# Low halves of six tables formed on TensorE, later ids broadcast by transfer, and the last steps reordered, in a DLRM interaction kernel

## What was changed

- `form_lo`: for the first six tables TensorE multiplies the raw table by the identity (fp32) and the high half by the negative identity (fp32r) and adds both in PSUM; ScalarE copies the sum to `hot_lo`. VectorE no longer subtracts for these six, and ScalarE no longer copies the high half to PSUM. Each `form_lo` stands in TensorE's order ahead of the pick before its own.
- The ids of all picks from the seventh on come by a DMA that broadcasts an int16 row over 125 partitions into a ring of three. The row numbers that they are compared with are copied to PSUM once. Only the first six picks still have a `spread_ids`.
- The transfers of the last four tables and of the weights are issued at other steps.
- The last steps are reordered: three turns of the last tile go ahead of the second half-gram of the tile before, and one first-layer unit goes behind the last tile's first half-gram, with the second half-gram between its two halves ("last halves apart").

```diff
-            rows = turns(NT - 2)
-            steps = rows[:2] + [("hidden2", c, 0)] + rows[2:] + [("gram", NT - 2, 0), ("y", c, 0), ("gram", NT - 2, 1)]
-            rows = turns(NT - 1)
-            steps += rows[:3] + [("hidden1", c + 1, 0)] + rows[3:] + [("hidden1", c + 1, 1)]
-            steps += [("gram", NT - 1, 0), ("gram", NT - 1, 1)]
+            rows, next_rows = turns(NT - 2), turns(NT - 1)
+            steps = rows[:2] + [("hidden2", c, 0)] + rows[2:] + [("gram", NT - 2, 0), ("y", c, 0)]
+            steps += next_rows[:3] + [("gram", NT - 2, 1), ("hidden1", c + 1, 0)] + next_rows[3:]
+            steps += [("gram", NT - 1, 0), ("gram", NT - 1, 1), ("hidden1", c + 1, 1)]
...
+        INSIDE = {("hidden1", LAST - 2, 1): ("gram", NT - 1, 1)}
...
+            def load_ids(p):
+
+                if p >= NFIRST + IDS_RING:
+                    sp.wait_ge(onehot_ready, sum(len(PARTS[a]) for a in range(p - IDS_RING + 1)))
+                cols = len(PICKS[p][2]) * P
+                sp.dma_start(hot_idx[:, p % IDS_RING, 0:cols],
+                             hot_ids[p:p + 1, 0:cols].to_broadcast([HP, cols])).then_inc(hot_ids_in[p % IDS_RING], 16)
...
-            for k in range(NHOT):
-                if RAW_AT[k] in RAW_AT[:k]:
-                    sp.wait_ge(lo_ready, max(i for i in range(k) if RAW_AT[i] == RAW_AT[k]) + 1)
+            for k in range(NFIRST):
                 load_table(k)
-                if k == 4:
-                    load_bottom(0)
+            load_bottom(0)
+            for p in range(NFIRST, NFIRST + IDS_RING):
+                sp.wait_ge(lo_ready, p - NFIRST + 2)
+                load_ids(p)
+            for k in range(NFIRST, NHOT - 1):
+                sp.wait_ge(lo_ready, max([i for i in range(k) if RAW_AT[i] == RAW_AT[k]] + [2]) + 1)
+                load_table(k)
             load_bottom(1)
...
+                elif kind == "pick" and x >= NFIRST:
+                    if x + IDS_RING < NPICK:
+                        load_ids(x + IDS_RING)
+                    if x == FIRST_PICK[-3] - 1:
+                        sp.wait_ge(lo_later, max(i for i in range(NHOT - 1) if RAW_AT[i] == RAW_AT[-1]) + 1 - NFIRST)
+                        load_table(NHOT - 1)
+                    if x == FIRST_PICK[-1]:
+                        load_weights()
...
-                dve.wait_ge(spread_done, p + 1)
+                if p < NFIRST:
+                    dve.wait_ge(spread_done, p + 1)
+                    ids_of, rows_of = idsP[0:HP, p % 2, 0:cols], rowid[CUT[n]]
+                else:
+                    dve.wait_ge(hot_ids_in[p % IDS_RING], 16 * ((p - NFIRST) // IDS_RING + 1))
+                    ids_of, rows_of = hot_idx[:, p % IDS_RING, 0:cols], rowidP[CUT[n]]
...
+            def make_lo(k):
+
+                n = LOADED[k]
+                act.wait_ge(lo_formed, k + 1)
+                nc.scalar.copy(hot_lo[n][:].rearrange("p c d -> p (c d)"),
+                               workP[0:HP, :, :].rearrange("p b n -> p (b n)")[:, 0:CUT[n] * P]).then_inc(lo_ready, 1)
...
+                if t > 0 and g == 0:
+                    act.wait_ge(work_full, WORK[("gram", t - 1, 1)] + 1)
...
+            def form_lo(k):
+
+                n = LOADED[k]
+                pe.wait_ge(hi_ready, k + 1)
+                if k > 0:
+                    pe.wait_ge(lo_ready, k)
+                hi = hot_hi[n][:].rearrange("p c d -> p (c d)")
+                for at in range(0, CUT[n] * P, 512):
+                    cols = slice(at, min(at + 512, CUT[n] * P))
+                    acc = workP[0:HP, at // 512, 0:cols.stop - at]
+                    nc.tensor.matmul(acc, ident[0:HP, 0:HP], raw[k][:, cols], start=True, stop=False)
+                    last = nc.tensor.matmul(acc, minusR, hi[:, cols], start=False, stop=True)
+                last.then_inc(lo_formed, 1)
...
-                if p + 2 < NPICK:
+                if p + 2 < NFIRST:
                     spread_ids(p + 2)
...
                 for k in range(2):
+                    if k == 1 and step in INSIDE:
+                        gram_unit(INSIDE[step][1], INSIDE[step][2])
...
+            form_lo(0)
             for step in STEPS:
                 kind, x, y = step
                 if kind == "pick":
+                    if x + 1 < NFIRST:
+                        form_lo(x + 1)
                     pick(x)
```

More of the change, by code:

```diff
@@ L60 @@
 NPICK = len(PICKS)
+NFIRST = len(FIRST)
+IDS_RING = 3
 FIRST_PICK = [next(p for p, b in enumerate(PICKS) if b[0] == n) for n in LOADED]
@@ L101, in columns_of, with dlrm_tower @@
     return [P * t + G * q + g for q in range(Q) for t in CHUNKS[c] for g in range(G)]
-def dlrm_tower(nc, bottom, ids, hot_ids, tables, w1, b1, w2, b2, w3, scratch, out):
+def dlrm_tower(nc, bottom, ids, first_ids, hot_ids, tables, w1, b1, w2, b2, w3, scratch, out):
     F32 = mybir.dt.float32
     F32R = mybir.dt.float32r
+    I16 = mybir.dt.int16
     I32 = mybir.dt.int32
@@ L125, in dlrm_tower @@
         hot_lo = [sb(f"hot_lo_{n}", [HP, CUT[n], P], F32R) for n in range(NHOT)]
-        hot_idf = sb("hot_idf", [P, RING * P], F32R)
+        hot_idx = sb("hot_idx", [HP, IDS_RING, RING * P], I16)
         onehot = sb("onehot", [HP, 3, 4, RING * P], F32R)
@@ L142, in dlrm_tower @@
         ident = sb("ident", [P, P])
-        identR = sb("identR", [P, P], F32R)
         emb_flat = embT[0:HP, :, :].rearrange("p b f -> p (b f)")
@@ L152, in dlrm_tower @@
         raw = [RAW[RAW_AT[k]][:, 0:CUT[n] * P] for k, n in enumerate(LOADED)]
-        hot_int = zT[0:NPICK, 0:2, :].rearrange("p c n -> p (c n)").bitcast(I32)
+        hot_int = zT[0:NFIRST, 0:2, :].rearrange("p c n -> p (c n)").bitcast(I32)
+        hot_idf = hot_lo[1][0:NFIRST, 0:4, :].rearrange("p c d -> p (c d)")
+        identR = hot_lo[1][0:NFIRST, 4, :]
+        minusR = hot_lo[1][0:HP, 5, 0:HP]
         featP = psum("featP", [P, 3, 512])
         idsP = psum("idsP", [P, 2, 512])
+        rowidP = {c: idsP[0:HP, 0, 16 * k:16 * k + c] for k, c in enumerate(sorted(set(CUT)))}
         workP = psum("workP", [P, 3, 512])
         ids_in = sem("ids_in")
-        hot_ids_in = sem("hot_ids_in")
+        first_ids_in = sem("first_ids_in")
+        hot_ids_in = [sem(f"hot_ids_in_{b}") for b in range(IDS_RING)]
         table_in = [sem(f"table_in_{s}") for s in sorted(set(RAW_AT))]
@@ L166, in dlrm_tower @@
         rowid_ready = sem("rowid_ready")
-        idf_zero = sem("idf_zero")
+        rowid_shown = sem("rowid_shown")
         consts_ready = sem("consts_ready")
         hi_ready = sem("hi_ready")
-        hi_shown = sem("hi_shown")
+        lo_formed = sem("lo_formed")
         lo_ready = sem("lo_ready")
+        lo_later = sem("lo_later")
         rows_in = [sem(f"rows_in_{s}") for s in range(ROWS_RING)]
@@ L294, in _ @@
             sp.dma_start(idx_all[:], ids).then_inc(ids_in, 16)
-            sp.dma_start(hot_int, hot_ids).then_inc(hot_ids_in, 16)
+            sp.dma_start(hot_int, first_ids).then_inc(first_ids_in, 16)
+            def load_ids(p):
[4 more added lines that the diff above has]
+                             hot_ids[p:p + 1, 0:cols].to_broadcast([HP, cols])).then_inc(hot_ids_in[p % IDS_RING], 16)
             def load_bottom(c):
@@ L306, in load_table, with load_weights @@
                         table_in[sorted(set(RAW_AT)).index(RAW_AT[k])], 16)
-            for k in range(NHOT):
-                if RAW_AT[k] in RAW_AT[:k]:
-                    sp.wait_ge(lo_ready, max(i for i in range(k) if RAW_AT[i] == RAW_AT[k]) + 1)
-                load_table(k)
-                if k == 4:
-                    load_bottom(0)
-            load_bottom(1)
[L315 to L319, removed]
+            def load_weights():
+                sp.wait_ge(lo_later, NHOT - NFIRST)
+                sp.dma_start(w1_sb[:], w1.rearrange("(c p) n -> p c n", p=P)).then_inc(weights_in, 16)
+                sp.dma_start(w2_sb[:], w2.rearrange("(c p) n -> p c n", p=P)).then_inc(weights_in, 16)
+                for dst, src in ((w3_sb, w3), (b1_sb, b1), (b2_sb, b2)):
+                    sp.dma_start(dst[:], src).then_inc(weights_in, 16)
+            for k in range(NFIRST):
+                load_table(k)
+            load_bottom(0)
[5 more added lines that the diff above has]
+                load_table(k)
+            load_bottom(1)
             def regroup(c):
@@ L417, in _ @@
         def _(dve):
-            nc.vector.memset(hot_idf[:].bitcast(F32), 0.0).then_inc(idf_zero, 1)
             dve.wait_ge(ident_ready, 1)
[L420 to L423, removed]
+            nc.vector.tensor_copy(identR, ident[0:NFIRST, :]).then_inc(consts_ready, 1)
+            nc.vector.tensor_scalar(minusR, ident[0:HP, 0:HP], -1.0, None, ALU.mult).then_inc(consts_ready, 1)
+            dve.wait_ge(first_ids_in, 16)
+            nc.vector.tensor_copy(hot_idf, hot_int).then_inc(consts_ready, 1)
             dve.wait_ge(rowid_ready, len(rowid))
@@ L429, in make_onehot @@
                 cols = len(tiles) * P
```

(49 more changed lines are left out.)

## What the kernel has to compute

```python
e = stack([tbl_f[ids[:, f]] for f in range(26)], axis=1)      # 2048 x 26 x 128, float32
all_emb = concatenate([bottom[:, None, :], e], axis=1)        # 27 features of 128
gram = einsum('bfd,bgd->bfg', all_emb, all_emb)
z = gram[:, i, j]                                             # the 351 pairs i < j
h = concatenate([z, bottom], axis=1)                          # 479
h = relu(h @ W_top1 + b_top1)                                 # 512
h = relu(h @ W_top2 + b_top2)                                 # 256
y = h @ W_top3                                                # 2048 x 1
```

## Baseline

| quantity | value |
| --- | --- |
| time, median of 3 runs | 382.7 us (380.76 to 383.04) |
| profiled execution, its own time | 383.29 us |
| its span | 381.3 us |
| TensorE busy | 347.9 us (91%) |
| VectorE busy | 226.5 us (59%) |
| ScalarE busy | 132.4 us (35%) |
| GpSimd busy | 260.8 us (68%), last gather issued at 344.75 us |
| granted TensorE clock, mean | 0.991 of full speed |
| chain that ended last | PE 79%, DVE 8%, DMA 5%, waiting for nothing shown 3% |

### Its profile

The page is one execution under the profiler, slowest core; times in us unless marked ns, Lnnn a source line. Parts: engine busy times, 40 slices in busy tenths (PEclk is TensorE's granted clock), DMA queues, the critical chain, the costliest instruction groups (busy, mean ns, idle before and its releaser), DMA issues.

```text
span 381.3 us, 12761 instructions
## 1 busy us (share of the span) xinstructions
PE 347.9 (91%) x5800; PEld 299.2 (78%) x5800; DVE 226.5 (59%) x183; ACT 132.4 (35%) x235; POOL 260.8 (68%) x280
## 2 busy tenths in 40 slices
PE   0777799899999999999999999999999989988985
PEld 0766687678788878878888878879888968977875
DVE  4799389999475665769666384657436613610221
ACT  2761453333251515124152424205252515244100
POOL 6777778777777777777777777777777777771000
PEclk9999899999999999999999999999999989999999
DMA  7984224466222631226312352226322632254130
GB/s 190 246 222 119 55 51 108 120 175 152 71 58 65 133 102 51 69 54 135 97 51 71 86 144 59 67 53 130 101 58 71 133 97 55 67 128 105 36 60 1
DMA packets 44602, 36.69 MB, mean 96 GB/s; under 512 B 33325, under 2 KB 38391, under 8 KB 44549
## 3 DMA queue, kind: packets, MB, share of 16 engines
q1 hardware_dynamic: 34169, 17.79, 19.9%
q0 software_dynamic: 8704, 17.84, 18.0%
q10 hardware_dynamic: 1675, 0.26, 0.4%
HBM read 29.67 MB, written 6.20 MB: 94 GB/s over the span
## 4 chain that ended last, share of the span: by engine, by line
PE 79%; DVE 8%; DMA 5%; issue 3%; ACT 2%; SPq 1%; DVEq 0%; ACTq 0%
PE featP L591 17%; PE featP L592 16%; PE workP L624 14%; PE workP L645 11%; PE workP L660 8%; PE featP L607 7%; DVE onehot L435 5%; PE workP L641 4%; DVE hot_lo L450 3%; PE idsP L564 2%; DMA embT<-table 2%; DMA scratch<-gram 1%; DMA w_sb<-table 1%; DMA zT<-scratch 1%; PE workP L673 1%
## 5 line engine op out<-in xcount | busy, mean ns | idle before, releaser
L364 POOL DMA_INDIRECT rows<-table,idx_all x272 | 259.9, 956 | 84.1 <-issue 81.0
L435 DVE TENSOR_TENSOR onehot<-idsP,rowid 125x1536 fp32r<-125x1536 f32 (+4 forms) x115 | 188.2, 1688 | 28.4 <-PE featP L592 27.4
L591 PE MATMUL featP<-onehot,hot_hi 125*128 125x512 f32 (+2 forms) x406 | 145.5, 367 | 14.6 <-DVE hot_lo L450 7.3
L592 PE MATMUL featP<-onehot,hot_lo 125*128 125x512 f32 (+2 forms) x406 | 141.1, 356 | 0.0
L591 PEld LDWEIGHTS featP<-onehot,hot_hi 125*128 125x128 f32 x406 | 78.6, 194 | 25.3 <-DVE hot_lo L450 7.6
L592 PEld LDWEIGHTS featP<-onehot,hot_lo 125*128 125x128 f32 x406 | 78.8, 194 | 7.4
L624 PEld LDWEIGHTS workP<-embT 128*32 128x32 f32 x4096 | 46.9, 109 | 24.3 <-issue 21.5
L624 PE MATMUL workP<-embT 128*32 128x27 f32 x4096 | 57.0, 195 | 8.8 <-issue 2.9
L497 ACT COPY hotT<-featP 128x512 f32<-128x512 f32 (+3 forms) x49 | 22.7, 473 | 95.1 <-PE featP L592 95.1
L645 PE MATMUL workP<-zT,w_sb 126*128 126x256 f32 (+1 forms) x216 | 49.1, 364 | 0.5 <-DMA zT<-scratch 0.4
L521 ACT COPY embT<-hotT 128x512 f32<-128x512 f32 (+1 forms) x44 | 35.7, 876 | 34.5 <-PE workP L624 27.4
(11 more groups left out here) (32 smaller groups left out, 96.1 us busy)
## 6 DMA issues: line engine op xcount, KB each, us to landing
scratch<-gram SPq DMA_DIRECT2D x28, 189.0 KB
rows<-table,idx_all POOLq DMA_INDIRECT x272
zT<-scratch SPq DMA_DIRECT2D x21, 126.0 KB
embT<-table SPq DMA_DIRECT2D x2, 560.0 KB
w_sb<-table SPq DMA_DIRECT2D x2, 560.0 KB
botT<-bottom SPq DMA_DIRECT2D x8, 128.0 KB, 2.4
w_sb<-w SPq DMA_DIRECT2D x1, 1024.0 KB
w_sb<-table SPq DMA_DIRECT2D x2, 448.0 KB
```

The lines of the kernel that those rows point to most:

```text
L364: nc.gpsimd.indirect_dma_start(rows[:, slot, m, :], None, tables[(COLD + HOT)[GROUP * g + m]], bass.IndirectOffsetOnAxis(ap=idx_all[:, k, ...
L435: nc.vector.tensor_tensor(onehot[:, j % 3, 0:hi - lo, 0:cols], idsP[0:HP, p % 2, 0:cols].unsqueeze(1).to_broadcast([HP, hi - lo, cols]), r ...
L591: nc.tensor.matmul(acc, hot_hi[n][:, c, :], columns, start=c == 0, stop=False)
L592: last = nc.tensor.matmul(acc, hot_lo[n][:, c, :], columns, start=False, stop=c == CUT[n] - 1)
```

## A guess before measuring

It took the start to wait for one-hot tiles and low halves, and TensorE to bound the steady part; +7.5 - 3 - 5, about -0.5 us, gave 382.0 us, range 377.5 to 387.5.

## On the chip

Change in run time: +2.8%.

The changed kernel takes 393.81 us (median of 4 runs, 392.22 to 395.64) against 382.18 us before: ratio 1.028, 95% interval 1.0234 to 1.0326. It is 11.6 us slower. Two of the four executions took 392.2 and 392.3 us and two 395.3 and 395.6; the profiled one is of the slower two. The profiled execution took 395.64 us with a span of 393.8 us, 12.5 more than before.

A forecast was written before the change was run, and what follows sets the result against it.

The forecast's parts named there:

- Forming in series with the picks: At the start, TensorE's forming adds to the picks: sixth pick ends near 46.5 us, 7.5 us late.
- Three microseconds won back by 100 us: Until 100 us, with both engines nearly full, only some 3 us of the late start is won back.
- Five microseconds from the spreads: Behind 100 us, some 26 spreads of 0.19 us each fall away, together 5 us, all on the path.
- The last steps: At the tail, the last gram moves ahead of most of a first-layer unit, its copies less covered; taken as zero.
- The way to slower: Strongest slower case: nothing won back up to 100 us, last gram and second layer wait another 2 us: 387 us.

## Looking back

### Why the prediction was wrong

**The main cause.** Forming the low halves on TensorE makes the kernel slower, and it is the whole of the loss: the kernel before with that part alone took 393.43 us against 383.54 (ratio 1.0294), the changed kernel without it 383.81 (1.0027), and the whole change 393.81 (1.028). In the trace with the forming alone 6.3 us of 10.0 are there when the first half-gram is copied and 5.4 still at tile 14; the other 4.6 come at the end, from late blocks of TensorE's instructions and a fall of its clock.

**Forming in series with the picks: right, a little too small.** I put the end of the sixth pick at 46.5 us, 7.5 late. My own terms, 16 for the first low half, 12.5 for five forms, 16.5 for six picks and 2.5 for turns and spreads, add up to 47.5, so 1 us of what is missing is a slip of addition. The copy of the sixth pick starts at 48.03 us in the changed kernel, against 38.86 before, and TensorE has no gap worth naming from 15.5 us on. The delay was 8.9 us at the first half-gram copy, 6.3 with the forming alone. Part of the difference is a later first table (high half cast at 7.52 us against 6.58; in the kernel before it was 7.94). Counted from that cast the delay is 9.3 us in the changed kernel and 7.7 with the forming alone. The rest grows by 0.3 to 0.4 us with each of the four spreads that stand between the picks (the second low half was cast at 18.54 us against 17.42, the sixth at 40.82 against 38.26). The changed kernel spreads ids from six partitions in place of 128. From the last matmul of a pick over such a spread to the next forming it takes 0.52 us (20.61 to 21.13), with 128 partitions 0.23 (19.50 to 19.73); why is not shown by a run of its own.

**Three microseconds won back by 100 us: the step that failed first.** Nothing was won back. I had taken 3 us off. The delay was 8.9 us at tile 0 and 9.3 at tile 1; with the forming alone 6.3 at tile 0, 6.1 at tile 1 and 5.9 at tile 2, at 105 us. Both engines were nearly full there (VectorE 30.74 of 32 us before, TensorE 29.89), and I took their few gaps for slack. VectorE's work in that stretch is the one-hots and four subtractions that the change leaves to it. It starts them when TensorE has freed the one-hot tiles, and then runs without a gap, in the changed kernel from 60.8 to 85.4 us. It starts late by the delay of TensorE (with the forming alone at 59.4 us, before at 53.5, so 5.9), so it ends late by it. What VectorE was spared lay ahead of that, in time that it then spent waiting: its longest wait for TensorE's picks was 12.4 us at the start.

**Five microseconds from the spreads: right in size until tile 12, then taken back in part.** The delay fell from 13.4 to 8.3 us between tiles 2 and 12. In the changed kernel without the forming the half-gram copies went from level with before at tile 4 to 2.6 us early at tile 12 and 4.5 at tile 13. Then the trip of the pairs through DRAM showed. From a second half-gram copy to the pairs being on their partitions it takes 14.5 us (306.35 to some 320.9), before 13.8 (296.84 to 310.6); with fewer spreads TensorE is there sooner, at 317.9. It waited 3.08 us, before 0.45. The six matmuls behind ran slowly in both kernels (2.92 us, before 2.93), so that is no loss of the change. From ScalarE's copy of tile 12 to VectorE's the delay grew from 8.3 to 10.1 us. That wait was not in my sum.

**The last steps: zero in my sum, 3.5 us in the trace, but no lever.** From the last half-gram copy to the end it took 24.9 us, before 21.4. Half a first-layer unit now lies behind the last half-gram, and TensorE waits 1.31 us for its copy. With the old order put back the changed kernel took 393.96 us, no less, with a stall of 2.02 us in the same stretch.

**What I had no term for: TensorE's own instruction supply.** In a half-gram TensorE takes a small matmul each 10 ns or so (128 in 1.28 us), and there it can stand, for 0.6 to 2.5 us, at fixed places of its instruction stream, waiting for nothing that the profile shows. The forming adds 48 matmul instructions and some waits, and moved such a stall from 69 instructions into a half-gram to 18, and put another of 1.74 us into the last half-gram. Behind that one the granted clock was 0.54 and the second layer took 5.34 us instead of 3.65. With the kernel before unchanged but for 52 small matmuls in idle time at the start, the stalls stood at the same places as with the forming, and it took 386.31 us against 383.51 (1.0072). With the forming and 76 more, so that the stream moved by 127, the stall was back at 70, the last half-gram had none, and the kernel took 390.81 (1.0129) instead of 393.43. The DMA rows of the page show the supply, in the kernel before:

```profile
q8 instruction: 45, 0.74, 0.8%
```

That is 16.4 KB a packet, and 45 packets for the 11,600 matmuls and weight loads of TensorE, some 256 instructions or 128 pairs each. The Trainium skill, "Runtime: NRT & Kernel Launch", section "Instruction fetch mechanics", says that each sequencer fetches its next block of 16 KiB, 256 instructions, by a DMA queue of its own, and that the cost is mostly hidden. By that, the trace agrees on the blocks; inside the half-grams the cost is not hidden, at 1.34, 1.47, 1.74, 1.75, 2.14, 2.46 and 2.52 us.

That a late block is the stall can be seen, as the traces hold the time of each packet of this queue (with the forming alone, the DMA view of 363.9 to 365.5 us counts one packet of q8). In us:

| kernel, place | packet of q8 | TensorE stands | from the packet's end until it goes on |
| --- | --- | --- | --- |
| forming alone, tile 14 | 349.31 to 350.25 | 349.60 to 351.73 | 1.5 |
| forming alone, last half-gram | 363.94 to 365.37 | 364.84 to 366.58 | 1.2 |
| before with 52 small matmuls, tile 14 | 344.36 to 345.29 | 345.30 to 346.64 | 1.4 |
| before with 52 small matmuls, last half-gram | 359.70 to 360.65 | 360.41 to 361.88 | 1.2 |
| forming and 76 small matmuls, tile 14 | 349.76 to 350.68 | 349.70 to 352.17 | 1.5 |
| before, tile 14 | 344.19 to 345.43 | 346.27 to 346.90 | 1.5 |
| changed, turn at 91 us | 92.01 to 93.04 | 91.36 to 94.28 | 1.2 |
| changed with the old last steps, same turn | 89.57 to 90.54 | 91.04 to 91.78 | 1.2 |
| changed with the weights later, same turn | 87.43 to 88.37 | not at all (it passes at 90.49) | 2.1 |

TensorE goes on 1.2 to 1.5 us behind the packet's end. The two stalls with the forming alone lie 381 matmuls apart, three blocks of 127. With the forming alone TensorE entered the block ahead of the first of them at about 348.2 us (an estimate, 127 matmuls back), the next packet started at 349.31, and TensorE went on at 351.73. So that block took 3.5 us, where 127 small matmuls of a half-gram take 1.3. A block that holds little else is done before the next one is there, and which block that is changes when places move.

**The way to slower.** I named it: nothing won back up to 100 us, and the end waits 2 us, 387 us. Its first half happened. It was short by the larger start, the wait for the pairs, the 3.5 us of the last steps, and a late block: in the profiled execution TensorE stood 2.93 us at 91 us in the middle of a turn and then ran at a granted clock of 0.68 to 0.75 until 100 us, 4.1 us between tiles 1 and 2. With the old last steps it stood 0.74 us there and lost nothing, with the weights' transfers one pick later it didn't stand. The table shows the same block late in the one, less in the other and early in the third, as the DMA engines' share from 88 to 91 us was 0.87, 0.59 and 0.25. That their load is what delays the packet rests on these three traces alone. The stalls of 1.7 to 2.1 us that the forming alone has in its last grams are 0.82 and 0.46 us in the whole change, whose places differ again.

Term by term, in the profiled execution: 8.9 us at the start where I had 7.5; 0.4 more lost up to tile 1 where I had 3 won back; 4.1 at the late block, without a term; 5.1 won behind it where I had 5; and 4.2 lost behind tile 12 where I had nothing. Together 12.5.

### What to carry to other kernels

Work moved from an engine that waits for TensorE to TensorE itself, which the others wait for, was paid in full here, and gaps in a stretch where two engines feed each other didn't pay it back: ask whether the second engine starts that stretch later too. When a change adds or removes instructions on an engine that runs long trains of very short ones, look in the timeline for idle time put to "issue" inside the trains. Set them beside the packets of the engine's instruction queue. Some microseconds can come from places having moved, and a handful of dummy instructions in idle time tells this apart from the change itself, if one also looks at what else the dummies do, such as bringing the engine to its fast pace. When a saving shortens the time between a transfer's start and its use, set it against the length of that trip first.

### What the runs showed of the hardware that I had not expected

- 52 small matmuls in idle time, which compute nothing that is used, made the kernel 2.8 us slower (1.0072, 1.0044 to 1.0099).
- TensorE's next block of instructions can come late: in eight stalls of 0.6 to 2.9 us it went on 1.2 to 1.5 us behind the end of a packet of its instruction queue, and each of these packets took 0.9 to 1.4 us.
- The length of such a stall is not fixed by its place: at 69 or 70 instructions into the same half-gram it was 0.63 us in the kernel before and 2.46 with the forming and a full round of shift.
- A stall of 1.74 us in the last half-gram was followed by three microseconds at a granted clock of 0.54, one of 1.47 us at nearly the same place and one of 2.02 us ahead of the second layer by none (clock 1.00).
